# Two more banks and a second buffer for the second half of the experts in the last stretch of a vision kernel

## What was changed

`xa` and `st` become the two halves of one tensor `sa` of two banks. In the last pass alone (`sampled` is false), the second half of the experts goes to `sa` and to `hid_end`, which lies in `wbuf[0]`; `up` of the second half stands right behind `up` of the first on TensorE, and its `relu` right behind the other on ScalarE. Each half then waits for the release of its own banks and buffer in the tile before.

```diff
@@ -145,6 +145,7 @@
         xg = sb("xg", [128, E, C])
         xgT = sb("xgT", [128, E // 2, 128])
         hid = sb("hid", [128, 2, 4, F])
+        hid_end = wbuf[0][:, :, :, :].rearrange("p k s c -> p (k s c)").rearrange("p (a n f) -> p a n f", a=2, f=F)
         yT = sb("yT", [128, 128])
         moe = sb("moe", [128, TILES, C])
         fst = sb("fst", [128, 6, TILES])
@@ -154,8 +155,8 @@
         wrow = qs[:, :, :].rearrange("p (n a) d -> p n (a d)", a=4)[:, 0:4, :]
 
 
-        xa = pb("xa", 512)
-        st = pb("st", 512)
+        sa = pb("sa", 1024)
+        xa, st = sa[:, 0:512], sa[:, 512:1024]
         xt = pb("xt", 512)
         cb = pb("cb", 1024)
         hb = pb("hb", 1024)
@@ -596,19 +597,24 @@
 
                 pe.wait_ge(x_taken, i * (2 * S2) + 2 * g + h + 1)
 
-                if past(i, 2 * S2, 2 * g + h):
-                    pe.wait_ge(h_relu, i * (2 * S2) + 2 * g + h)
+                same = 0 if sampled or 2 * g + h == 0 else 1
+                if past(i, 2 * S2, 2 * g + h - same):
+                    pe.wait_ge(h_relu, i * (2 * S2) + 2 * g + h - same)
 
                 if sampled:
                     pe.wait_ge(kv_copied, (i + 1) * S2 + g + h)
+                elif 2 * g + h == 1:
+                    pe.wait_ge(sT_taken, PAIRS * S2)
+                    pe.wait_ge(xa_emptied, PAIRS * XA_USES)
+                bank = hb if sampled or h == 0 else sa
                 for n in range(4):
                     for a in range(2):
                         half = slice(a * C, (a + 1) * C)
-                        last = mm(hb[:, a * 512 + n * F:a * 512 + (n + 1) * F], w1[half, 4 * h + n, :], xgT[half, 4 * h + n, :],
+                        last = mm(bank[:, a * 512 + n * F:a * 512 + (n + 1) * F], w1[half, 4 * h + n, :], xgT[half, 4 * h + n, :],
                                   start=True, stop=True)
                 last.then_inc(h_filled, 1)
 
-            def down(i, g, h):
+            def down(i, g, h, sampled):
 
 
                 pe.wait_ge(h_relu, i * (2 * S2) + 2 * g + h + 1)
@@ -619,7 +625,7 @@
                 for n in range(4):
                     for a in range(2):
                         e = 8 * h + 2 * n + a
-                        last = mm(yb[a * C:(a + 1) * C, 0:128], w2[:, e * C:(e + 1) * C], hid[:, a, n, :],
+                        last = mm(yb[a * C:(a + 1) * C, 0:128], w2[:, e * C:(e + 1) * C], (hid if sampled or h == 0 else hid_end)[:, a, n, :],
                                   start=(h == 0 and n == 0), stop=(h == 1 and n == 3))
                 last.then_inc(h_used, 1)
 
@@ -656,6 +662,8 @@
                     if not first:
                         up(i - 1, g, 0, not last)
                     next(attn, None)
+                    if last:
+                        up(i - 1, g, 1, False)
                     if g:
                         if not first:
                             output(i - 1, g - 1)
@@ -669,17 +677,17 @@
                         sample_kv(i, g)
                     next(attn, None)
                     if not first:
-                        down(i - 1, g, 0)
+                        down(i - 1, g, 0, not last)
                     if g < TILES:
                         next(side, None)
-                    if not first:
-                        up(i - 1, g, 1, not last)
+                    if not (first or last):
+                        up(i - 1, g, 1, True)
                     next(attn, None)
                     next(side, None)
                     if gated:
                         inputs_T(i * S2 + (g + 1 - S2), 1)
                     if not first:
-                        down(i - 1, g, 1)
+                        down(i - 1, g, 1, not last)
                     next(attn, None)
                     if g < TILES:
                         next(side, None)
@@ -915,13 +923,14 @@
                 act.wait_ge(x_filled, n * 2 + h + 1)
                 copy(xgT[:, 4 * h:4 * h + 4, :].rearrange("p e n -> p (e n)"), xt[:, :]).then_inc(x_taken, 1)
 
-            def relu(i, g, h):
+            def relu(i, g, h, sampled):
                 act.wait_ge(h_filled, i * (2 * S2) + 2 * g + h + 1)
 
-                if past(i, 2 * S2, 2 * g + h):
-                    act.wait_ge(h_used, i * (2 * S2) + 2 * g + h)
-                nc.scalar.activation(hid[:, :, :, :].rearrange("p a n f -> p (a n f)"), hb[:, :],
-                                     ACT.Relu).then_inc(h_relu, 1)
+                same = 0 if sampled or 2 * g + h == 0 else 1
+                if past(i, 2 * S2, 2 * g + h - same):
+                    act.wait_ge(h_used, i * (2 * S2) + 2 * g + h - same)
+                to, bank = (hid[:, :, :, :], hb) if sampled or h == 0 else (hid_end, sa)
+                nc.scalar.activation(to.rearrange("p a n f -> p (a n f)"), bank[:, :], ACT.Relu).then_inc(h_relu, 1)
 
             def outputs_T(i, g):
                 act.wait_ge(h_used, i * (2 * S2) + 2 * g + 2)
@@ -978,8 +987,10 @@
                             softmax_exp(i - 1, 3)
                     next(attn, None)
                     if not first:
-                        relu(i - 1, g, 0)
+                        relu(i - 1, g, 0, not last)
                     next(attn, None)
+                    if last:
+                        relu(i - 1, g, 1, False)
                     if done:
                         output(*done)
                     next(side, None)
@@ -992,8 +1003,8 @@
                     next(attn, None)
                     if g < TILES:
                         next(side, None)
-                    if not first:
-                        relu(i - 1, g, 1)
+                    if not (first or last):
+                        relu(i - 1, g, 1, True)
                     next(attn, None)
                     next(side, None)
                     if gated:
```

## What the kernel has to compute

```python
h = tok(x)                          # sampled attention, 1024 queries of 64 channels for each image
h = h + attn(layernorm(h))          # linear attention, 4 heads of 32
z = layernorm(h)
# ffn(z): 16 experts, all of them computed, two of them weighed for each token
topk_vals, topk_idx = jax.lax.top_k(z @ gate_w + gate_b, 2)
topk_w = jax.nn.softmax(topk_vals, axis=-1)
hid = jax.nn.relu(jnp.einsum('bsh,ehf->bsef', z, w1) + b1)      # 64 -> 128, 16 experts
expert_out = jnp.einsum('bsef,efh->bseh', hid, w2) + b2         # 128 -> 64
sel = jnp.take_along_axis(expert_out, topk_idx[:, :, :, None], axis=2)
y = z + jnp.sum(topk_w[..., None] * sel, axis=2)
h = h + layernorm(y) * gamma + beta
```

## The kernel as it stood

| what | before |
|---|---|
| time, median of 3 runs | 3750.1 us (3749.3 to 3761.7) |
| the profiled execution: its time, its span | 3757.71 us, 3755.9 us |
| granted clock of TensorE, mean over the span | 0.946 of full speed |
| TensorE (PE) busy | 3207.3 us, 85% |
| VectorE (DVE) busy | 2799.0 us, 75% |
| GpSimd (POOL) busy | 2230.8 us, 59% |
| ScalarE (ACT) busy | 2131.5 us, 57% |
| `relu` from `hb` to `hid` (L923), all 512 | 525.1 us, 1026 ns each |
| copy of `xt` to `xgT` (L719), all 512 | 306.7 us, 599 ns each |
| PE's share of the chain that ended last | 49% |

### One profiled run, no edit

How to read it: one execution, slowest core, us unless ns; L and a number is a source line. 1 busy time by engine, 2 the same in 40 slices (tenths; PEclk the granted TensorE clock), 3 DMA queues, 4 the chain that set the end, 5 groups by cost and what they waited for, 6 DMA issues and landing times.

```text
span 3755.9 us, 96392 instructions
## 1 busy us (share of the span) xinstructions
PE 3207.3 (85%) x36896; PEld 2769.6 (74%) x36896; DVE 2799.0 (75%) x4768; ACT 2131.5 (57%) x4401; POOL 2230.8 (59%) x2052
## 2 busy tenths in 40 slices
PE   2576989889898998989898898989989898998887
PEld 1355878778787877878787787877778787777776
DVE  1148788887778778777877877787787878778863
ACT  1233656666465656656565565656656575665554
POOL 0277767576665657665665766656576665757700
PEclk9977999999899999999999998999999999999999
DMA  4693947557393755739376583947648393753300
GB/s 149 212 337 110 313 132 243 189 181 241 108 296 116 234 190 176 243 114 286 120 233 194 155 260 99 295 128 228 203 149 265 101 301 122 225 183 95 93 4 7
DMA packets 682088, 688.13 MB, mean 183 GB/s; under 512 B 76156, under 2 KB 599408, under 8 KB 665072
## 3 DMA queue, kind: packets, MB, share of 16 engines
q1 hardware_dynamic: 583280, 412.66, 35.8%
q0 software_dynamic: 98304, 268.57, 22.3%
HBM read 406.34 MB, written 274.73 MB: 181 GB/s over the span
## 4 chain that ended last, share of the span: by engine, by line
PE 49%; DVE 23%; ACT 10%; issue 7%; DMA 5%; SPq 3%; POOL 2%; ACTq 0%; DVEq 0%; POOLq 0%
PE hb L607 10%; PE yb L622 8%; PE st L462 6%; DVE kv_sb L1057 5%; DMA img<-x_dram 5%; PE xa L395 5%; PE hb L480 4%; ACT hid L923 4%; DVE wbuf L1057 3%; PE xt L395 3%; PE cb L395 2%; POOL gath L369 2%; PE xa L417 2%; DVE xg L1057 2%; SPq L325 2%
## 5 line engine op out<-in xcount | busy, mean ns | idle before, releaser
L369 POOL DMA_INDIRECT gath<-corner_map,idx x2048 | 2230.6, 1089 | 1333.3 <-issue 736.0
L1057 DVE TENSOR_TENSOR wbuf<-gath,w 128x1024 f32<-128x1024 f32 x512 | 617.8, 1222 | 178.0 <-PE st L462 110.5
L923 ACT ACTIVATE hid<-hb 128x1024 f32<-128x1024 f32 x512 | 525.1, 1026 | 335.1 <-PE hb L607 325.1
L607 PE MATMUL hb<-xgT,w 64*128 64x128 f32 x8192 | 624.6, 293 | 105.5 <-ACT kv_sb L719 101.0
L607 PEld LDWEIGHTS hb<-xgT,w 64*128 64x128 f32 x8192 | 537.5, 196 | 206.0 <-issue 204.2
L622 PE MATMUL yb<-hid,w 128*64 128x128 f32 x8192 | 582.0, 284 | 93.2 <-ACT hid L923 44.9
L622 PEld LDWEIGHTS yb<-hid,w 128*64 128x64 f32 x8192 | 456.9, 140 | 180.8 <-ACT hid L923 102.5
L462 PE MATMUL st<-id_sb,wbuf 128*128 128x128 f32 x3328 | 433.0, 282 | 58.4 <-issue 36.3
L395 PE MATMUL xa<-id_sb,img 128*128 128x128 f32 x2048 | 358.7, 303 | 121.3 <-DVE outb L1407 58.9
L462 PEld LDWEIGHTS st<-id_sb,wbuf 128*128 128x128 f32 x3328 | 370.4, 144 | 89.5 <-issue 63.4
L719 ACT ACTIVATE rows<-xa 128x512 f32<-128x512 f32 x512 | 306.4, 598 | 224.8 <-PE xa L395 222.9
(11 more groups left out here) (192 smaller groups left out, 4124.9 us busy)
## 6 DMA issues: line engine op xcount, KB each, us to landing
corner_map<-rows SPq DMA_DIRECT2D x224, 1024.0 KB
img<-x_dram SPq DMA_DIRECT2D x128, 1024.0 KB
gath<-corner_map,idx POOLq DMA_INDIRECT x2048
corner_map<-rows SPq DMA_DIRECT2D x32, 960.0 KB
out_dram<-outb SPq DMA_DIRECT2D x32, 256.0 KB
interp_sb<-interp_dram SPq DMA_DIRECT2D x1, 1024.0 KB
w<-w_dram SPq DMA_DIRECT2D x1, 512.0 KB
w<-w_dram SPq DMA_DIRECT2D x2, 252.0 KB
```

The source lines that it names most:

```text
L369: pool.indirect_dma_start(gath[s][:, p, :], None, corner_maps[par].rearrange("y x c -> (y x) c"), bass.IndirectOffsetOnAxis(idx[par][:, g, ...
L607: last = mm(hb[:, a * 512 + n * F:a * 512 + (n + 1) * F], w1[half, 4 * h + n, :], xgT[half, 4 * h + n, :], start=True, stop=True)
L923: nc.scalar.activation(hid[:, :, :, :].rearrange("p a n f -> p (a n f)"), hb[:, :], ACT.Relu).then_inc(h_relu, 1)
L1057: return V.tensor_tensor(out_, a, b, op)
```

## Forecast, written ahead of the run

In the last pass TensorE's work was taken as fixed (5.85 us a bare tile), with only waits to win: 5 us in the bare stretch plus 2 us among attention, 7 us or 0.2%, giving 3743 us, range 3737 to 3751.

## Measured

The kernel needs nearly the same time, 0.40% less.

The changed kernel took 3736.06 us (median of 20 runs, 3723.19 to 3749.44) against 3750.68 us for the kernel before in the same comparison (20 runs, 3736.72 to 3761.70). The ratio is 0.9960, with a 95% interval from 0.9947 to 0.9972: 10.5 to 20 us less. The profiled execution took 3729.18 us, with a span of 3727.4 us and a mean granted clock of 0.949.

The account below looks back on a forecast made before the run.

Parts of the forecast that it names:

- Where it acts, and which way: Last pass alone, about 133 of 3756 us: 7 us faster; the fifteen sampled passes keep their order and waits.
- The wait that goes: Bare tile of the last pass: TensorE's 0.54 us idle before down, for relu of its own half, disappears.
- the wait that stays: Bare tile: the first down still waits for the copy of moe, behind both relus on ScalarE; 0.3 to 0.4 us.
- 5.85 us of a tile are TensorE's work and 0.98 us are gaps: Bare tile of 6.83 us split into busy and idle time; with the change about 6.25 us, 0.55 less.
- The bare stretch: Last pass behind 3686.4 us, only experts left: 8.7 tiles, each 0.55 us shorter, win 5 us.
- The attention stretch: Last pass before 3686.4 us, attention interleaved: 2 us won of TensorE's 7.4 us idle in 46.4 us.
- The other side: Last pass: second relu delays evictions and moe, denser matmuls cost clock; 0.5 us a tile lost, 3758 us; no chance given.

## Looking back

### Why the prediction was too small

The main cause of the measured outcome is the order: in the last pass both ups of a tile stand together, with both relus behind them, so that relu of the second half runs under other work of TensorE. The same banks and buffer with the old order left a tile at 6.82 us and the time at 3750.1 us against 3753.39 us (ratio 0.9995, 0.9977 to 1.0013); with the order a tile takes 6.04 us instead of 6.83 and the last pass 122.80 us instead of 134.05 us. The banks let the two ups stand together, and the buffer lets the two relus do so: with the second buffer taken away, a wait of 0.59 us was back and the tile took 6.34 us.

- **Where it acts, and which way.** The prediction had the last pass alone gain, by 7 us. That it is the last pass is right as far as runs can tell: 11.25 us are seen in it, the measured interval is 10.5 to 20 us, and the start of the last pass lay between 3594.5 and 3612.8 us in six kernels with the same sampled passes. The median difference of 14.6 us is 3.4 us more than the last pass shows; whether any of that is real is open.
- **The wait that goes and the wait that stays.** The wait of 0.54 us for relu went, and that for moe stayed at 0.32 us (the prediction: 0.3 to 0.4).
- **The step that failed: "5.85 us of a tile are TensorE's work and 0.98 us are gaps".** It took TensorE's busy time as fixed, so that only idle time could be won, and gave a tile 6.25 us; it took 6.04. The two numbers are also averages that take in the last tile and a wait for VectorE: a plain bare tile had 5.99 us busy and 0.84 idle. Busy time fell too, and made up 5.54 of the 11.25 us (some of it, in the attention stretch, by the clock). Two things showed why in the bare tiles, where the clock was 1.00. First, 16 matmuls of up hand over after 0.89 us to another up and after 1.09 or 1.10 us to anything else; in a kernel whose `output` went to another bank, so that nothing waited any more, a tile took 5.65 us, and with the two ups moved apart there it took 5.85 us. The change puts them together and wins this 0.20 us in each tile. Second, a gap costs more than its idle time: against the 5.65 us of the tile without waits, one of 0.32 us cost 0.39 (6.04 us) and one of 0.59 us cost 0.69 (6.34 us). Relu's gap of 0.54 us with about 0.1 more, and the 0.20 us, make 0.84, and the tile fell by 0.79.
- **The bare stretch: 5 us forecast, 8.9 measured** (59.26 to 50.33 us from the first down of tile 7 to the last down, where the prediction cuts). TensorE's idle time fell by 5.3 us, as forecast. What was missed is the busy time, which fell by 3.6 us: about 1.0 is one up that the changed kernel has done ahead of the cut, 1.6 are eight tiles at 0.20, and the remaining 1.0 is about what nine gaps of relu cost beyond their idle time. Part of the 5.3 us isn't that of a plain tile either. The very last tile has no transposes for a next one to hide relu, so the old order waited 1.12 us there instead of 0.54. And the one tile in which VectorE had the last steps of the layernorm to do took 7.08 us before (3700.19 to 3707.27, with a wait of 0.41 us for `xg`), and none does after. The two waits in the timeline before:

```profile
3706.68 0.66 PE L395 MATMUL xt<-id_sb,xg 128*128 128x128 f32 x4 [0.41 <-DVE xg L1057]
...
3744.70 1.09 PE L622 MATMUL yb<-hid,w 128*64 128x128 f32 x16 [1.12 <-ACT hid L923]
```

- **The attention stretch: 2 us forecast, 2.3 measured at the same cut** (74.79 to 72.47 us from the second down of the last sampled tile to the first down of tile 7), or about 3.3 with the up done ahead. (With the old order kept for the tiles 0 to 7, the last pass took 126.7 us, 3.9 more than with the whole change; 0.8 of that is tile 7, which is bare.) That the size is near is luck, for the 2 us were to be idle time, and TensorE's idle time fell by only 0.4 us. The waits of `down` for relu fell from 3.2 to 0.5 us up to the first down of tile 8, but those for moe grew from 5.3 to 7.0 us and that for `xg` from 1.4 to 2.2 us. The rest is busy time, 62.6 to 60.7 us, in spite of the up more, and the clock has a part in it that isn't separated. It fell to 0.50 of full speed, the lower level of 1.2 GHz, after down had stood idle for 2.0 us in tile 1 and 2.6 us in tile 5 before, and for 2.9 us in tile 1 after. Of the 74.79 us the old order lost 7.0 us of clock (0.91 over 39.01 us, 0.98 over 18.58, 0.82 over 17.20); the changed kernel lost 5.3 us of 72.47 (0.87 over 40.74, 1.00 over the rest). Two more kernels with the new order up to there fell in both tiles and took 72.28 and 72.27 us, with a clock of 0.93 over the whole, so the time won, 2.2 to 2.5 us, doesn't hang on whether the clock falls in tile 5.
- **The other side.** The prediction's way to a loss was that moe and attention's copies stand behind a second relu, and that denser matmuls cost clock. The first did happen, by the longer waits for moe just told, but did not take all that was won. The second did not: the granted clock was 0.93 in the attention stretch up to tile 7, as against 0.91 before, and 1.00 behind it in both.

That the ups have a price at their edge agrees with the Trainium skill, "TensorEngine Tiling (Array Packing)", section "Key Properties": changing the tiling mode drains the engine. In the rows up is 64x128, down 128x64, the transposes 128x128; a tile had six changes of mode and has five, and the kernel with the ups apart has six again and costs 0.20 us more. No run here sees the drain itself, and what makes the 0.20 us is thus argued; that they hang on where the ups stand is shown. The Trainium skill's "Perfetto Trace Analysis", section "Tensor Engine Instruction (MATMUL, LD_WEIGHTS)", says that the ends of matmuls are estimated; it fits that groups overlap in the traces, as the up of 1.16 us from 3693.77 us is followed by the next group's weights at 3694.66. The prices of a gap beyond its idle time, 0.07 and 0.10 us, rest on such ends.

### What to carry to other kernels

Where one engine goes round another in turns, ask first whether a second buffer lets the producer do two turns in a row; banks and buffer alone were worth nothing (6.82 us a tile), with the order 0.79 us, and without the second buffer 0.49. Don't take TensorE's busy time as work: price an order from start to start of its groups, and look at which group hands over to which, because the same 16 matmuls took 0.89 or 1.09 us. For a change in a short stretch, compare the stretch between two marks of the program; ahead of it, six kernels with the same work here lay up to 18 us apart.

### What the runs showed of the hardware

- The same group of 16 matmuls on halves of 64 rows cost 0.20 us more when a group of another shape stood behind it than when one of its own did, with all operands ready and the clock granted in full.
- A gap of TensorE cost 0.07 to 0.10 us beyond its idle time as the profile gives it (0.32 us idle cost 0.39, 0.59 us cost 0.69, one pair of kernels for each), less than the 0.27 us that I expected.
- Behind one idle time of 2.6 us in tile 5 the clock fell in the kernel before (to 0.82 over the 17.2 us that follow), and behind one of 2.88 us in the same tile of the changed kernel it did not (1.00 over 14.20 us), though it did in two kernels with that same order. When it falls is not a matter of the order alone.
- With every wait gone, TensorE was busy for 28.26 of 28.26 us at a granted clock of 1.00, the upper level of 2.4 GHz, with nothing but groups of 2 to 16 matmuls of 128 columns or fewer.
- Fifteen passes of the same work ended between 3594.5 and 3612.8 us in the profiles of six kernels: a scatter of 18 us, wider than the effect studied.
